# Two-layer window attention beside causal attention: rotary factors on raw projections, norms afterwards on GpSimd, a packed first tile in layer 1

## The chip, the cores and the metric

The kernel runs on all 8 cores of one Trainium2 chip. A core has five engines that run their own instruction streams in order: TensorE (PE, with its weight loads shown as PEld), VectorE (DVE), ScalarE (ACT), GpSimd (POOL) and SyncE (SP), which here only issues DMAs. Each core works on its own half of one sequence and exchanges nothing with the others. The metric is the device time of the slowest core in microseconds.

## The reference

Two independent blocks read the same x (4 sequences of 512 tokens, 128 features); their results are added. The first is causal attention with 8 heads of 16 features and a small additive bias. The second is a two-layer transformer with window attention (8 heads of 64 features, windows of 64 tokens that look one window back), in which q and k are divided by their norm per head and then rotated and scaled by position:

```python
q = l2norm(q) * qs
k = l2norm(k) * ksc
q, k = rotary_xpos(q, k)     # q*cos*scale + rotate_half(q)*sin*scale; k with 1/scale
o = local_attention(q, k, v) # softmax(8 * q k^T + mask) v, per window
x = x + o @ wo
h = layernorm(shift_token(x)) * lg + lb
h = h @ w1 + b1
a, g = jnp.split(h, 2, axis=-1)
x = x + (a * gelu(g)) @ w2 + b2
```

The norm is one number per head and token, and rotation is linear, so that the norm may be applied before or after the rotation.

## The kernel before, in words

A core holds 512 tokens as four tiles of 128, of which 320 are its own. The window part works on three tiles (t = 1, 2, 3) in each of two layers, numbered n = 0 to 5: 0 to 2 are layer 0, 3 to 5 are layer 1. Tiles 0 and 3 need only their second window of 64 tokens as queries. The feed-forward part runs in two chunks of tokens (192 and 128). Everything is float32 except the causal part's q and k, which are split into three bfloat16 parts each. These parts go out to DRAM (`spill`) and come back stacked in `stq` and `stk`, so that one matmul of depth 100 gives a product of float32 accuracy.

One text table, `ORDER`, holds some 240 steps. Every engine walks through that table and does its own share of each step, so that the table sets the order on each engine, and semaphores tie the engines together. A star on a step moves its elementwise work to the other of two possible engines. PSUM has eight banks: two (`HELD`) for the q and k projections of window tiles, five in a ring for everything else, and `acc`, the causal part's output sum.

The steps of a window tile n, and of its half w (0 is q, 1 is k), with the lines of the profile:

- `qkv n w`: PE projects xs with `Wf` into a held bank (L1124); ACT squares it into `sq` (L818).
- `sums n`, `log n`, `newton n`: DVE sums the squares (L968) and clamps them (`ssc`, L970); ACT takes ln and exp(-0.5 ln) (L779, L781); DVE does one Newton step in three small instructions (L976, L978, L981, the last writes `rn`, the inverse norm).
- `norm n w`: DVE multiplies the held bank with `rn` into `qkn` (L990); the bank is free after this.
- `cos n w` on DVE (`qkn` times a table into `qk`, L1003) and `sin n w` on POOL (`qkn` with its halves exchanged, times a table, into `rs`, L551); `add n w` on POOL (L536) adds the two in `qk`.
- `ropeT n w`: PE transposes `qk` (L1186); ACT, or DVE where starred, copies the result to `bdq` (q, block by block) and `kT`.
- `score n w` (here w is the window): PE; DVE takes the row maxima `wmx` (L1023); `exp` on ACT (L833); `weights`: DVE takes reciprocals (L1032) and DVE or POOL multiplies (L608); `wT`, `pv`: PE; then `wo`, `centre`, `var`, `rstd` (POOL L739 raises to -0.5), `mlp`, `w2`, the latter five in two chunks.

The tables of cos and sin, multiplied with the layer's scales, are made on POOL in the step `tables` (L521) from `rq`, which a DMA brings.

The causal part: `mqkv w` projects q and k, `split w` and DVE's `rest` (L961) make the three parts, and SP's `spill_out` and `spill_in` (L640, L648) send them out and bring them back. `mmax g k` (10 steps for each group g of four heads) gives row maxima (DVE L1086), `mmaxT` transposes those and adds them as rows of `stq`, then `mexp g k` (11 per group) gives exponentials (ACT L870), `mpv` sums them with v into `acc`, `mcopy` copies `acc` to `oraw`, `mden` spreads the row sums with a matmul and DVE takes their reciprocal (L1103), and `mscale` (POOL L744) multiplies. `outx`, `out0` and `out` collect all results in one bank per chunk.

In the prologue DVE takes the statistics of x, POOL raises the variance to -0.5 (L707), and `clear` zeroes `bdq` (L710) on POOL.

## Time and profile before

| what | value |
|---|---|
| median of 3 runs | 121.92 us |
| the three runs | 122.12, 121.92, 117.43 us |
| the profiled execution, its own time | 117.99 us |
| its span (first to last instruction, slowest core) | 116.2 us |
| spans of the eight cores | 114.7 to 116.2 us |
| PE busy | 94.6 us, 81% |
| DVE busy | 90.7 us, 78% |
| ACT busy | 67.5 us, 58% |
| POOL busy | 54.6 us, 47% |
| DMA queue, share of 16 engines | 26.7% |

All times inside an execution are microseconds from the start of the span. The span is 1.8 us shorter than the execution's own time. "Busy" adds up the instructions of one engine; matmuls are pipelined, so that for PE it is the time covered by matmuls. A wait is told by its releaser, the instruction whose semaphore came last.

### The profile page before, as it was taken

Reading aid. Unit: us, or ns where it says so; the run is one execution under the profiler, and the core shown is the slowest. Engines: PE = TensorE matmul, PEld = TensorE weight load, DVE = VectorE, ACT = ScalarE, POOL = GpSimd, SP = SyncE. Lnnn points to the kernel's source line nnn. Section 1 sums busy time; section 2 is a strip of 40 time slices with the busy share of each in tenths; the row PEclk is TensorE's granted clock in tenths of the full one; section 3 lists DMA queues with packets and bytes.
Section 4 is the critical chain, followed back from the end, with each engine's and each line's share of the span. In section 5 each row is a group of like instructions: output and inputs, shape, how many; then the busy total and the mean of one; then the engine's idle time right before and its main releaser. Section 6 shows DMA issues by size and latency. Waiting matters only on the chain.

```text
span 116.2 us, 2379 instructions; the slowest of 8 cores (114.7 to 116.2 us)
## 1 busy us (share of the span) xinstructions
PE 94.6 (81%) x753; PEld 68.2 (59%) x753; DVE 90.7 (78%) x197; ACT 67.5 (58%) x192; POOL 54.6 (47%) x55
## 2 busy tenths in 40 slices
PE   0019969889368599899999998697789999999991
PEld 0004324854237488677884954253567779979990
DVE  0477699994998974999987979999996988418922
ACT  4002425854786908636408999755989995293410
POOL 4280747589579403784001174695891030830200
PEclk9999999967999999999999999999999999999999
DMA  2999998256378300000000100030000010000002
GB/s 75 213 252 280 307 328 286 65 139 136 102 179 166 92 1 0 0 6 0 0 0 6 46 8 0 0 90 8 0 0 3 6 24 21 0 6 0 0 0 56
DMA packets 5198, 8.43 MB, mean 73 GB/s; under 512 B 855, under 2 KB 3551, under 8 KB 5087
## 3 DMA queue, kind: packets, MB, share of 16 engines
q1 hardware_dynamic: 5187, 8.29, 26.7%
q8 instruction: 6, 0.10, 0.3%
q14 instruction: 5, 0.04, 0.1%
HBM read 6.37 MB, written 0.85 MB: 62 GB/s over the span
## 4 chain that ended last, share of the span: by engine, by line
PE 50%; DVE 26%; ACT 8%; issue 8%; DMA 3%; POOL 3%; DVEq 0%; ACTq 0%; POOLq 0%
PE ps L1124 42%; DVE ss L968 5%; ACT pw L833 4%; DVE qk L1003 3%; PE ps L1213 3%; DVE rn L981 3%; DMA xtok<-in_x 3%; DVE qkn L990 3%; ACT sq L818 3%; DVE wmx L1023 2%; PE acc L1124 2%; PE ps L1186 2%; DVE pw L608 2%; POOL qk L536 1%; DVE vpe L889 1%
## 5 line engine op out<-in xcount | busy, mean ns | idle before, releaser
L1124 PE MATMUL ps<-Wf,xs 128*128 128x512 f32 x36 | 21.6, 710 | 3.2 <-DVE qkn L990 1.8
L551 POOL TENSOR_TENSOR rs<-qkn,rt 128x512 f32<-128x512 f32 x12 | 16.0, 1343 | 7.6 <-DVE qkn L990 4.7
L536 POOL TENSOR_TENSOR qk<-qk,rs 128x512 f32<-128x512 f32 x12 | 16.3, 1357 | 7.0 <-DVE qk L1003 7.0
L833 ACT ACTIVATE pw<-ps,wmx 128x128 f32<-128x128 f32 x40 | 14.1, 371 | 6.0 <-DVE wmx L1023 6.0
L818 ACT ACTIVATE sq<-ps 128x512 f32<-128x512 f32 x12 | 7.1, 597 | 11.4 <-PE ps L1124 11.3
L1124 PE MATMUL ps<-cb 128*128 128x128 bf16 (+2 forms) x58 | 12.7, 244 | 0.7 <-ACT bdq L812 0.7
L1003 DVE TENSOR_TENSOR qk<-qkn,rt 128x512 f32<-128x512 f32 x12 | 13.0, 1087 | 0.0
L1086 DVE TENSOR_REDUCE mmx<-ps 128x1 f32<-128x512 f32 (+2 forms) x20 | 11.5, 626 | 0.1
L1124 PEld LDWEIGHTS ps<-Wf,xs 128*128 128x128 f32 x36 | 6.8, 220 | 8.2 <-issue 8.1
L1124 PEld LDWEIGHTS ps<-kT,bdq 128*128 128x128 f32 x80 | 10.4, 191 | 2.0 <-issue 1.7
L1124 PE MATMUL ps<-kT,bdq 128*128 128x128 f32 x80 | 10.6, 276 | 1.0 <-ACT kT L752 1.0
L870 ACT ACTIVATE pm<-ps 128x320 f32<-128x320 f32 (+1 forms) x22 | 9.7, 490 | 3.0 <-PE ps L1124 2.1
L968 DVE TENSOR_REDUCE ss<-sq 128x8 f32<-128x512 f32 x12 | 8.0, 682 | 4.3 <-ACT sq L818 4.3
L1186 PE MATMUL ps<-cf,qk 128*128 128x128 f32 x48 | 8.1, 294 | 2.7 <-POOL qk L536 2.5
L1186 PEld LDWEIGHTS ps<-cf,qk 128*128 128x128 f32 x48 | 5.6, 148 | 7.3 <-POOL qk L536 5.3
L608 POOL TENSOR_TENSOR pw<-pw,wrec 128x512 f32<-128x512 f32 x3 | 3.1, 1039 | 13.2 <-DVE wrec L1032 13.2
L757 ACT ACT_TABLE_LOAD x6 | 7.7, 1283 | 1.8 <-POOL vl L697 1.7
L833 ACT ACTIVATION_READ_ACCUMULATOR pw<-ps,wmx 128x1 f32 x40 | 8.4, 209 | 0.0
L739 POOL TENSOR_TENSOR rl<-vl,mhalf 128x2 f32<-128x2 f32 (+1 forms) x4 | 2.5, 639 | 11.8 <-DVE vl L1051 11.8
L990 DVE TENSOR_TENSOR qkn<-ps,rn 128x512 f32<-128x512 f32 x12 | 7.9, 685 | 0.2
L858 ACT ACTIVATE gl<-ps,sm 128x192 f32<-128x192 f32 (+3 forms) x12 | 4.6, 393 | 5.9 <-PE ps L1124 5.9
L1023 DVE TENSOR_REDUCE wmx<-ps 128x4 f32<-128x512 f32 x10 | 6.9, 685 | 1.3 <-PE ps L1124 1.3
(114 smaller groups left out, 214.7 us busy)
## 6 DMA issues: line engine op xcount, KB each, us to landing
lay<-in_layers SPq DMA_DIRECT2D x2, 789.0 KB, 10.0
ve<-va SPq DMA_DIRECT2D x8, 128.0 KB, 2.3
Wf<-in_wqkv SPq DMA_DIRECT2D x3, 256.0 KB, 5.7
Wf<-in_wqkv SPq DMA_DIRECT2D x1, 768.0 KB, 9.9
stk<-spill SPq DMA_DIRECT2D x6, 128.0 KB, 4.0
stq<-spill SPq DMA_DIRECT2D x6, 96.0 KB, 3.4
...
```

Of the source, the lines that this page charges most:

```text
L536: eng.tensor_tensor(qk[:, b, hs, :], qk[:, b, hs, :], rs[:, b, hs, :], ALU.add).then_inc(s_qk[w], 1)
L551: eng.tensor_tensor(rs[:, b, hs, :].rearrange("p h (a d) -> p h a d", a=2), qkn[:, b, hs, :].rearrange("p h (a d) -> p h a d", a=2)[:, :, ...
L818: act.activation(sq[:, n % 2, FH * w:FH * w + FH, :], bank(st, 0).rearrange("p (h d) -> p h d", h=FH), ACT.Square)\
L833: act.activation(pw[:, b, w, c, :], src[:, P * c:P * c + P], ACT.Exp, bias=wmx[:, b, k:k + 1], accum_out=wsum[:, b, k:k + 1])\
L870: act.activation(pm[:, k % NPM, 0:wd], bank(st, 0)[:, 0:wd], ACT.Exp).then_inc(s_pm, 1)
L968: dve.tensor_reduce(ss[:, b, hs], sq[:, b, hs, :], AX.X, ALU.add).then_inc(s_ss, 1)
L990: dve.tensor_tensor(qkn[:, b, hs, :], bank(("qkv", n, w), 0).rearrange("p (h d) -> p h d", h=FH), rn[:, b, hs].rearrange("p (h a) -> p h a ...
L1003: dve.tensor_tensor(qk[:, b, hs, :], qkn[:, b, hs, :], rt[:, l, 2 * w, i:i + 1, :].to_broadcast([P, FH, FD]), ALU.mult)\
L1023: dve.tensor_reduce(wmx[:, b, NP * w:NP * w + NP], src, AX.X, ALU.max, negate=True)\
L1086: dve.tensor_reduce(mmx[:, hs[0]:hs[-1] + 1, I - TILE0], src, AX.X, ALU.max, negate=True)\
L1124: return pe.matmul(o, a, b, start=start, stop=stop)
L1186: i = pe.transpose(o[:, P * c:P * c + P], qk[:, n % 2, h:h + 2, :].rearrange("p h d -> p (h d)"), identf)
```

## The change

The change touches the following parts.

- `norm`, `cos`, `sin`, `add` become `rot`, `add`, `norm`. `rot n w` is two DVE instructions that read the raw projection in PSUM: times cos into `qk` (L1045 of the changed file) and, with halves exchanged, times sin into `rs` (L1050). `add` and `norm` then work in `qk` in SBUF, unstarred on POOL and starred on DVE. `qkn` is gone; the held bank is free after `rot`.
- Tile 3 is packed: its q and k for the 64 tokens that are needed are projected by two matmuls of 64 columns into the two halves of the partitions of one bank, so that `sq`, `sums`, `rot`, `add`, `norm` and `ropeT` run once and not twice. Its tables come with a DMA of their own (`pk`, 96 KB), and `tables 1` becomes six instructions.
- `mden`: ACT takes ln and exp(-ln) of the row sums (128x320 each), and two DVE instructions do a Newton step in place of the reciprocal.
- `rstd` on PE becomes a transpose in place of a matmul with the identity.
- `mqkv 0` and its parts run on the 384 columns that are used, not on 512.
- `warm k n`: n matmuls of 512 columns on a zeroed bfloat16 tile `spin` into `acc`, 32 in all (12 and 4 ahead of the first real ones, then 5, 4, 2 and 5 in layer 0).
- SP's sending and bringing of the parts become steps (`put`, `get`) of their own in the table.
- The table `ORDER` is written anew.

```diff
-xn 0, xT 0, clear, xn 1, xcopy 0, geo, sums 0, xcopy 1, newton 0, tables 0, qkv 0 0, qkv 0 1, sin 0 0,
+warm 0 12, put 0 0, xn 0, warm 1 4, xT 0, xn 1, xT 1, geo, qkv 0 0, xcopy 0, xcopy 1, sums 0, qkv 0 1, mqkv 0,
...
             if kind == "qkv":
                 w = u[2]
-                return (s_qkn, 2 * a + w + 1) if w < 2 else (s_va, a + 1)
+                return (s_rs, 2 * a + w + 1) if w < 2 else (s_va, a + 1)
...
             eng.tensor_tensor(
-                rs[:, b, hs, :].rearrange("p h (a d) -> p h a d", a=2),
-                qkn[:, b, hs, :].rearrange("p h (a d) -> p h a d", a=2)[:, :, ::-1, :],
-                rt[:, l, 2 * w + 1, i:i + 1, :].rearrange("p h (a d) -> p h a d", a=2)
-                .to_broadcast([P, FH, 2, FD // 2]), ALU.mult).then_inc(s_rs, 1)
+                qk[:, b, hs, :], qk[:, b, hs, :],
+                rn[:, b, hs].rearrange("p (h a) -> p h a", a=1).to_broadcast([P, FH, FD]),
+                ALU.mult).then_inc(s_qk[w], 1)
...
-                elif kind == "sin" and not starred(st):
-                    sin(pool, st)
-                elif kind == "add" and starred(st):
+                elif kind == "add" and not starred(st):
                     add(pool, st)
+                elif kind == "norm" and not starred(st):
+                    norm(pool, st)
...
+                elif kind == "mden":
+                    g = st[1]
+                    table(EXP_LOG)
+                    act.wait_ge(*filled(st, 0))
+                    if g:
+                        act.wait_ge(s_mrec, g)
+                    act.activation(mr0[:, :], bank(st, 0)[:, 0:OWN], ACT.Ln).then_inc(s_mln, 1)
+                    act.wait_ge(s_mln, g + 1)
+                    act.activation(mr0[:, :], mr0[:, :], ACT.Exp, scale=-1.0).then_inc(s_mr0, 1)
...
-                    dve.tensor_tensor(qk[:, b, hs, :], qkn[:, b, hs, :],
+                    dve.tensor_tensor(qk[:, b, hs, :], src.rearrange("p (h d) -> p h d", h=FH),
                                       rt[:, l, 2 * w, i:i + 1, :].to_broadcast([P, FH, FD]), ALU.mult)\
-                        .then_inc(s_rc, 1)
...
+                        .then_inc(s_rc, 1 + packed(n))
+                    if n >= 2:
+                        dve.wait_ge(s_sum[w], parts(n - 2, w))
+                    dve.tensor_tensor(
+                        rs[:, b, hs, :].rearrange("p h (a d) -> p h a d", a=2),
+                        src.rearrange("p (h a d) -> p h a d", h=FH, a=2)[:, :, ::-1, :],
+                        rt[:, l, 2 * w + 1, i:i + 1, :].rearrange("p h (a d) -> p h a d", a=2)
+                        .to_broadcast([P, FH, 2, FD // 2]), ALU.mult).then_inc(s_rs, 1 + packed(n))
...
-                        i = mm(bank(st, 0)[:, k * wd:k * wd + wd], rl[0:wd, slot:slot + 1].to_broadcast([wd, P]),
-                               identf[0:wd, 0:wd])
+                        i = pe.transpose(bank(st, 0)[:, k * wd:k * wd + wd], rl[0:wd, slot:slot + 1].to_broadcast([wd, P]),
+                                         identf[0:wd, 0:wd])
```

The first place is DVE in layer 0, from the first inverse norm on. Before, it stands like this (`rna` and `rn` are the Newton step, `rest` belongs to the split):

```order
L976 TENSOR_TENSOR rna<-rn 128x16
L978 SCALAR_TENSOR_TENSOR rna<-rna,ssc 128x16
L981 SCALAR_TENSOR_TENSOR rn<-rna,rn 128x16
L990 TENSOR_TENSOR qkn<-ps,rn 128x512
L915 COPY xs<-ps 64x256
L990 TENSOR_TENSOR qkn<-ps,rn 128x512
L1003 TENSOR_TENSOR qk<-qkn,rt 128x512
L961 TENSOR_TENSOR rest<-ps,part 128x512
L968 TENSOR_REDUCE ss<-sq 128x8 x2
L970 TENSOR_SCALAR ssc<-ss 128x16
L1003 TENSOR_TENSOR qk<-qkn,rt 128x512
```

The same place of the changed kernel:

```order
L1007 TENSOR_TENSOR rest<-ps,part 128x384
L1045 TENSOR_TENSOR qk<-ps,rt 128x512
L1050 TENSOR_TENSOR rs<-ps,rt 128x512
L1045 TENSOR_TENSOR qk<-ps,rt 128x512
L1050 TENSOR_TENSOR rs<-ps,rt 128x512
L1007 TENSOR_TENSOR rest<-ps,part 128x512
L1024 TENSOR_TENSOR rna<-rn 128x16
L1026 SCALAR_TENSOR_TENSOR rna<-rna,ssc 128x16
L1032 SCALAR_TENSOR_TENSOR rn<-rna,rn 128x16
L1045 TENSOR_TENSOR qk<-ps,rt 128x512
L1050 TENSOR_TENSOR rs<-ps,rt 128x512
L566 TENSOR_TENSOR qk<-qk,rs 128x512
```

The four products of tile 0 now stand ahead of the Newton step, and wait for the tables and not for the norm; an add (L566) has come to DVE.

The second place is POOL in layer 0, from the tables on. Before:

```order
L521 TENSOR_TENSOR rt<-rq 128x2x3x32 x2
L551 TENSOR_TENSOR rs<-qkn,rt 128x512
L536 TENSOR_TENSOR qk<-qk,rs 128x512
L551 TENSOR_TENSOR rs<-qkn,rt 128x512
L536 TENSOR_TENSOR qk<-qk,rs 128x512
L551 TENSOR_TENSOR rs<-qkn,rt 128x512
L725 TENSOR_TENSOR part<-rest,part 128x512
L536 TENSOR_TENSOR qk<-qk,rs 128x512
```

The changed kernel, down to the multiplication of the softmax weights (L634):

```order
L543 TENSOR_TENSOR rt<-rq 128x2x3x32 x2
L566 TENSOR_TENSOR qk<-qk,rs 128x512
L578 TENSOR_TENSOR qk<-qk,rn 128x512
L749 TENSOR_TENSOR part<-rest,part 128x384
L578 TENSOR_TENSOR qk<-qk,rn 128x512 x3
L749 TENSOR_TENSOR part<-rest,part 128x512
L566 TENSOR_TENSOR qk<-qk,rs 128x512 x2
L634 TENSOR_TENSOR pw<-pw,wrec 128x512
```

Twelve products and sums of layer 0 have become three sums and four norms; the third part of the causal k (the second L749) stands behind the norms of tile 1.

The third place is PE between the output projection of layer 1 (`wo`) and the layer norm's mean (`xa` times `cf`). Before:

```order
L1124 MATMUL ps<-oT,lay 128x128 x4
L1124 MATMUL ps<-stq,stk 128x256
L1124 MATMUL ps<-cb 128x128
L1124 MATMUL ps<-stq,stk 128x256
L1124 MATMUL ps<-cb 128x128
L1124 MATMUL ps<-xa,cf 128x192
```

The changed kernel:

```order
L1180 MATMUL ps<-oT,lay 128x128 x4
L1180 MATMUL ps<-xa,cf 128x192
L1180 MATMUL ps<-stq,stk 128x128
L1180 MATMUL ps<-cb 128x128
```

Two of the three exponential steps that stood behind `wo` have moved ahead of the last `pv`; the third stays between the two means.

## Rows read from the trace of the kernel before

**Rows 1.** The page's head and its line of busy times.

```profile
span 116.2 us, 2379 instructions; the slowest of 8 cores (114.7 to 116.2 us)
...
PE 94.6 (81%) x753; PEld 68.2 (59%) x753; DVE 90.7 (78%) x197; ACT 67.5 (58%) x192; POOL 54.6 (47%) x55
```

**Rows 2.** Stretches: from:to, length, busy by engine, granted clock, DMA.

```profile
14.10:42.90 28.80, 22.20 (x129) 14.37 (x130) 25.66 (x49) 17.64 (x52) 18.33 (x15) 0.94 0.58 155
42.90:62.20 19.30, 18.68 (x179) 14.45 (x178) 16.91 (x39) 9.33 (x29) 6.85 (x7) 1.00 0.00 1
62.20:86.50 24.30, 20.80 (x154) 13.26 (x154) 22.26 (x45) 20.34 (x47) 15.77 (x13) 1.00 0.08 19
86.50:98.70 12.20, 12.20 (x156) 9.62 (x156) 10.34 (x18) 10.45 (x45) 2.36 (x3) 1.00 0.05 13
98.70:105.80 7.10, 6.97 (x69) 6.23 (x67) 2.65 (x9) 4.24 (x9) 3.93 (x4) 1.00 0.01 2
```

**Rows 3.** Timeline: start, length, engine, line, operation, [idle before, releaser].

```profile
12.02 2.09 POOL L521 TENSOR_TENSOR rt<-rq 128x384 f32<-128x384 f32 x3 [3.49 <-DMA rq<-in_rope]
...
42.94 0.69 DVE L1023 TENSOR_REDUCE wmx<-ps 128x4 f32<-128x512 f32 x1 [0.48 <-PE ps L1124]
45.27 0.18 DVE L1032 RECIPROCAL wrec<-wsum 128x4 f32<-128x4 f32 x1 [1.64 <-ACT pw L833]
```

**Rows 4.** Groups by line and shape: busy us, mean ns, idle before.

```profile
L536 POOL TENSOR_TENSOR qk<-qk,rs 128x512 f32<-128x512 f32 x12 | 16.3, 1357 | 7.0 <-DVE qk L1003 7.0
L551 POOL TENSOR_TENSOR rs<-qkn,rt 128x512 f32<-128x512 f32 x12 | 16.0, 1343 | 7.6 <-DVE qkn L990 4.7 <-issue 2.9
...
L1003 DVE TENSOR_TENSOR qk<-qkn,rt 128x512 f32<-128x512 f32 x12 | 13.0, 1087 | 0.0
...
L968 DVE TENSOR_REDUCE ss<-sq 128x8 f32<-128x512 f32 x12 | 8.0, 682 | 4.3 <-ACT sq L818 4.3
L990 DVE TENSOR_TENSOR qkn<-ps,rn 128x512 f32<-128x512 f32 x12 | 7.9, 685 | 0.2
...
L608 DVE TENSOR_TENSOR pw<-pw,wrec 128x512 f32<-128x512 f32 x7 | 5.4, 770 | 0.2
...
L981 DVE SCALAR_TENSOR_TENSOR rn<-rna,rn 128x16 f32<-128x16 f32 x6 | 4.9, 811 | 0.2
...
L1103 DVE RECIPROCAL mrec<-ps 128x320 f32<-128x320 f32 x2 | 4.3, 2153 | 0.3 <-PE ps L1124 0.3
...
L976 DVE TENSOR_TENSOR rna<-rn 128x16 f32<-128x16 f32 x6 | 1.0, 172 | 0.0
```

**Rows 5.** Timeline: POOL and DVE instructions that meet.

```profile
21.36 1.30 POOL L536 TENSOR_TENSOR qk<-qk,rs 128x512 f32<-128x512 f32 x1 [0.77 <-DVE qk L1003]
...
21.57 1.13 DVE L981 SCALAR_TENSOR_TENSOR rn<-rna,rn 128x16 f32<-128x16 f32 x1
...
66.46 1.27 POOL L551 TENSOR_TENSOR rs<-qkn,rt 128x512 f32<-128x512 f32 x1 [2.92 <-issue]
66.51 0.68 DVE L990 TENSOR_TENSOR qkn<-ps,rn 128x512 f32<-128x512 f32 x1
```

**Rows 6.** Timeline of SP and PE: the last stacks are asked for; the first maxima.

```profile
34.65 3.92 SPq L648 DMA_DIRECT2D stk<-spill  x3
...
44.97 0.38 PE L1124 MATMUL ps<-stk,stq 97*128 97x512 bf16 x1
```

**Rows 7.** Timeline of the end of layer 1: exponential, table load, rstd, first gelu.

```profile
101.53 0.60 ACT L870 ACTIVATE pm<-ps 128x512 f32<-128x512 f32 x1 [2.12 <-PE ps L1124]
...
104.44 0.93 PE L1124 MATMUL ps<-cf,rl 96*128 96x96 f32 x6
...
106.77 0.42 ACT L858 ACTIVATE gl<-ps,sm 128x192 f32<-128x192 f32 x1 [1.58 <-PE ps L1124]
```

**Rows 8.** Timeline of PE: first projections, and those of tile 1.

```profile
8.75 3.75 PE L1124 MATMUL ps<-Wf,xs 128*128 128x512 f32 x4 [0.56 <-DVE xs L915]
...
16.70 2.81 PE L1124 MATMUL ps<-Wf,xs 128*128 128x512 f32 x6 [0.79 <-DVE xs L915]
```

**Rows 9.** Spans and granted clock of single cores, and of a die.

```profile
core 1: 116.2 us, clock 0.985
...
die 0 (median of its cores): 115.4 us, clock 0.999
```

235 lines of the change are left out of this document (140 added, 95 removed).

## The prediction, made before the changed kernel ran

> **What bounds the kernel now.** I read the page's totals first: PE is busy for 94.6 us of 116.2, DVE for 90.7, ACT for 67.5, POOL for 54.6 [rows 1]. No engine is full over the whole span, so I cut the span at events that all engines pass and read the busy times by stretch [rows 2]. From 14.1 to 42.9 (window attention of layer 0) DVE is the fullest, 25.66 of 28.8 us, with PE at 22.2. From 42.9 to 62.2 (causal maxima, feed-forward of layer 0) PE fills 18.68 of 19.3. From 62.2 to 86.5 (projections of layer 1 among causal exponentials) DVE fills 22.26 of 24.3, PE 20.8, ACT 20.34. From 86.5 to 105.8 PE is full: 12.2 of 12.2, then 6.97 of 7.1. So DVE sets the pace in the first and third stretch and PE in the others. What the change takes from DVE counts only in the first and third, and there only until the next fullest engine takes over.
>
> The groups by shape tell why DVE is slow there [rows 4]. A product with one operand in PSUM (L990) takes 0.685 us each time. The product of two SBUF operands (L1003) takes 1.087 in the mean, and the last Newton instruction on 16 columns (L981) takes 0.811 where its neighbour of the same size takes 0.172 (L976). The timeline shows the reason: L981 starts 0.2 us after a POOL sum and ends as that sum ends, after 1.13 us, while a PSUM product that starts 0.05 us after a POOL product takes 0.68 as ever [rows 5]. A DVE instruction with two SBUF operands waits here until POOL's instruction is over.
>
> This is weighed against the Trainium skill, page "SBUF — State Buffer", section "SBUF: two separate sides": DVE and GpSimd share a pair of ports under an exclusive lock, and a DVE instruction with two SBUF inputs is in that contention. By that rule the ten sums and norms that the new table puts on DVE would each stand behind a POOL instruction wherever they meet one; that is rival B below, and the trace agrees that such waits occur.
>
> **The change part by part.** The sum is made against the profiled execution: span 116.2, time 117.99, so 1.8 us lie around the span. The median of the runs shown is 121.92, 3.9 above it, the lowest 117.43. I forecast an execution like the profiled one.
>
> *Start, until 14.1.* The cleared tile moves behind POOL's powers, PE gets 16 filler matmuls ahead of its first work, and x is transposed before the projections. I cost all of it at nothing, because the first rotary product waits for the tables, which wait for their DMA until 12.02 and take 2.09 us on POOL, until 14.1 [rows 3]. The fillers may halve the first projections: four passes took 3.75 us at the start, six took 2.81 at 16.7 [rows 8]. That is up to 1.9 us, all ahead of 14.1 and so covered; if the tables came earlier, it would count.
>
> *Layer 0 on DVE, 14.1 to 42.9.* From the first rotary product to the row maximum of the last tile's first window (the reduction at 42.94 [rows 3]) DVE will do, by the means of [rows 4]: 12 rotary products from PSUM at 0.685 (8.2 us); 5 sums and norms with two SBUF operands at 0.77, taken from the nearest one, L608, which has some waits in it (3.9); 4 sums of squares at 0.682 (2.7) and 3 maxima at about the same (2.1); one rest of the split (0.7) and two copies (1.4); three Newton steps of three at 0.172 (1.5), since few POOL instructions stand beside them; three weight products with reciprocals at 0.94 (2.8); small ones, 0.8. That is 24.1 us. Before, it was 25.66 in the same stretch, with 3.1 idle. The chain behind the last projection is shorter: before, a norm (0.685), a POOL product (1.34) and a POOL sum (1.36) stood between the inverse norm and PE; now one norm does, on POOL (bounded by the same kind of instruction, 1.34 to 1.36) or on DVE (0.77), and the rotary products run beside the sums of squares. So I keep 1.8 us of idle, for the first scores and for the last tile's copy of keys. 14.1 + 24.1 + 1.8 = 40.0, against 42.9: **2.9 gained**. Bounds: 1.0 if each of the 5 meets a POOL instruction, 4.3 if the idle falls to 0.4.
>
> *Causal maxima, 42.9 to 62.2.* PE's first maxima now stand right behind the last tile's first scores, before the other work of tiles 1 and 2; before, DVE waited 1.64 us there, at 45.27 [rows 3]. But PE has only 0.6 us of idle [rows 2], and `rstd` as a transpose takes at most 0.3 off. **0.5 gained**, bounds 0 and 0.9.
>
> *Layer 1's projections, 62.2 to 86.5.* DVE loses 6 norms at 0.685 (4.1), 6 cosines at 1.087 (6.5), one sum of squares (0.7), and of three Newton steps most of the waits, 3 x (0.811 - 0.172) = 1.9, of which I take 1.5, as POOL falls from 12 instructions to 5 here. It gains 10 rotary products (6.9) and 3 sums and norms (2.3). 22.3 - 12.8 + 9.2 = 18.7. PE loses only the 4 transposes of the tile's keys: the two packed matmuls have as many columns to stream as the two they replace. I take 0.6 for those and 0.2 for `rstd`: 20.0. ACT loses a square and half of the copies, about 1.2: 19.1. PE is now the fullest, at 20.0. Three engines this near to each other won't overlap without gaps: DVE left 2.0 idle before, I leave 2.4. 24.3 - 22.4 = **1.9 gained**. Bounds: 0.8, and 4.3 with PE full.
>
> *Rest of layer 1, 86.5 to 105.8.* Here PE is full and loses about 0.4 by `rstd`. But ACT was busy for 10.45 of 12.2 and gets two exponentials that came later before (0.6 each, as the one at 101.53 [rows 7]) and ln and exp of 128x320, each bounded by that 0.6 from above and by nothing below; I take 0.9 for both: 12.55, 0.35 over the stretch. DVE gets rid of 2.15 us per reciprocal (L1103 [rows 4]) for two PSUM instructions of about 0.5, off the path. **0.0 gained**, bounds -1.2 and 1.0. At the end the second pair of ln and exp stands ahead of the table load, so the first gelu comes about 0.9 later than it would, relative to what precedes it (now at 106.77 [rows 7]). PE's `outx` steps, which stand behind the first three `mlp` steps, hide it; without them it costs 0.9.
>
> *Clock.* The slowest core has a granted clock of 0.94 in the first stretch [rows 2], where PE falls to the lower level for some 3 us, and ends 0.8 us behind the die's median [rows 9]. Such a fall comes on some cores only. I take half: **0.4 gained**, bounds 0 and 0.8.
>
> Sum: 2.9 + 0.5 + 1.9 + 0.0 + 0.4 = 5.7; span 110.5, time 112.3.
>
> **The rivals.**
>
> *A, the forecast:* 112.3. *C, everything overlaps:* layer 0 gives 4.3, maxima 0.9, projections 3.5, the end 0.4, clock 0.4: 9.5, time 108.5. For it speaks that DVE is relieved in both stretches where it is the fullest; against it that PE and ACT have only 3.5 and 4 us of air in the third.
>
> *B, DVE and POOL stand in each other's way:* 8 of the sums and norms on DVE (5 and 3) take 0.6 us more each, and POOL's norms, on which PE waits directly now, are held up as long. Layer 0 gives nothing then, the projections 0.1, and with the maxima and the clock 1.0 is left: 117.0. For it speaks L1003 at 1.087; against it that POOL has 7 instructions in place of 12 in layer 0, and that 22 of the DVE instructions now read PSUM.
>
> *D, the tables are the bound:* rotary products can't start before 14.1, and DVE has nothing else by then, so that the first tile gains nothing over before, when it did its norms in that time. Layer 0 gives 0: 115.2. Against it: the second and third tile don't depend on this.
>
> *E, the other side, late stacks:* the third part of k stands on POOL behind both norms of tile 1, which wait for that tile's Newton step, and SP has six loads to issue behind it (the last three took 3.92 us and ended at 38.6 [rows 6]). PE's first maxima, at 44.97 before, are due at about 40.2 now, and PE waits in order. By the walk above the third part is ready at about 29 and the last stack lands at about 38. Each us past 40.2 costs one; it turns into slower by over 2% at 48.3, ten later than the walk.
>
> **How the numbers follow.** A 0.60, C 0.15, B 0.14, D 0.06, E 0.05. Time 112.3. All bounds at once give 106.7 and 117.4; leaving out a tenth on each side gives 108.4 to 116.2. An execution as far above the profiled one as the median was (3.9) would come to 116.2, the range's upper end. About 2% is what a measurement of this kernel can tell from no change. Faster by over 2% means below 115.6: A, C and D, 0.81. Within it: B, 0.14. Slower: E, 0.05.
>
> **What the profile of the changed kernel would show.** Rotary products at 0.69 us whether POOL runs or not (if 1.1, the reading of PSUM operands is wrong); the last tile's first maximum in layer 0 at about 40 and `mmaxT` at about 59; POOL below 45 us busy; the packed projection as long as before on PE; DVE below PE in the stretch before the scores of layer 1; ACT nearly full around the softmax of layer 1; no DVE or PE wait on the stacks. The prediction is wrong if DVE sums and norms take over 1.2 in the mean, if PE waits for `stk`, or if PE's granted clock falls in the stretches that PE fills, where 3 us at half clock cost 1.5.

## The result, and the profile after

The changed kernel takes 111.67 us (median of 4, 110.05 to 112.38). The kernel before, run beside it, takes 119.68 (median of 4, 117.41 to 122.12), and the ratio is 0.943 with a 95% interval from 0.938 to 0.948. (The medians take all executions; the ratios leave out the slow ones, which are the two of before above 121 us, where one half of the chip ran at a lower clock than the other, and the changed kernel's 111.88 and 112.38, which are over 1.5% above its fastest.) So the ratio flatters the change a little: 111.67 beside the 117.42 of before's other two is 0.951. A later series gave 111.85 beside 117.38. By these medians the change gains 5.5 to 5.8 us, faster by over 2%, and 112.3 was forecast.

The profiled execution took 111.88 us with a span of 110.1. The page's head and busy line, which answer to [rows 1]:

```profile
span 110.1 us, 2427 instructions; the slowest of 8 cores (106.4 to 110.1 us)
...
PE 99.8 (91%) x775; PEld 70.9 (64%) x775; DVE 80.9 (73%) x204; ACT 67.6 (61%) x196; POOL 38.1 (35%) x48
```

DVE lost 9.8 us of busy time and POOL 16.5. PE is now the fullest by far, but 10.3 of its 99.8 us are fillers. New is the spread: the cores lay within 1.5 us of each other, and now within 3.7. The spans and granted clocks of some cores, beside [rows 9]:

```profile
core 0: 106.4 us, clock 1.000
...
core 5: 110.1 us, clock 0.969
...
core 7: 108.7 us, clock 0.984
```

To compare the kernels without the spread I cut a core of each that kept its full clock at six points: the start of layer 0 (the first rotary product after; before, 14.10 as in [rows 2], which on this core is no event, as its first norm starts at 14.35), last tile's first row maximum in layer 0, transposed causal maxima, window maximum `score 3 1`, first centred hidden row of layer 1, last row out. The columns are those of [rows 2]. Core 0 before, span 114.7:

```profile
14.10:41.47 27.37, 20.08 (x130) 13.49 (x131) 25.70 (x46) 17.18 (x50) 18.85 (x14) 1.00 0.61 162
41.47:59.78 18.31, 17.71 (x178) 14.31 (x177) 16.18 (x36) 8.51 (x27) 6.85 (x7) 1.00 0.00 1
59.78:83.76 23.98, 20.95 (x151) 12.77 (x150) 21.73 (x47) 20.37 (x47) 14.53 (x12) 1.00 0.08 19
83.76:103.69 19.93, 19.29 (x226) 15.91 (x224) 13.70 (x28) 15.43 (x57) 7.55 (x7) 1.00 0.04 9
```

Core 0 after, span 106.4:

```profile
13.45:38.37 24.92, 21.85 (x139) 14.58 (x139) 21.70 (x49) 17.26 (x50) 9.90 (x9) 1.00 0.83 188
38.37:56.60 18.23, 17.38 (x179) 13.87 (x177) 16.57 (x36) 8.83 (x28) 7.59 (x11) 1.00 0.01 2
56.60:75.23 18.63, 17.90 (x139) 11.39 (x141) 16.67 (x46) 17.18 (x41) 6.10 (x6) 1.00 0.10 24
75.23:95.10 19.87, 19.73 (x229) 16.19 (x221) 12.66 (x31) 15.95 (x62) 6.75 (x7) 1.00 0.04 9
```

By the end of layer 0 3.1 us are gained (41.47 against 38.37). Of these 0.9 lie in the start, as DVE's first work on a held bank begins at 13.45 in place of 14.35, and 2.2 in layer 0 itself (27.12 from there, then 24.92). The causal maxima gain 0.1, the projections of layer 1 5.35, the rest 0.1; from 103.69 and 95.10 to the span's end it is 11.0 and 11.3, a loss of 0.3. The slowest core after, core 5, in the same stretches:

```profile
15.29:41.94 26.65, 24.47 (x141) 16.80 (x140) 21.79 (x49) 17.33 (x50) 9.88 (x9) 0.91 0.68 152
41.94:60.17 18.23, 17.37 (x179) 13.87 (x177) 16.57 (x37) 8.84 (x28) 7.57 (x11) 1.00 0.01 2
60.17:78.81 18.64, 17.92 (x139) 11.36 (x141) 16.68 (x46) 17.19 (x41) 6.10 (x5) 1.00 0.10 24
78.81:98.67 19.86, 19.73 (x229) 16.19 (x221) 12.65 (x30) 15.94 (x62) 6.73 (x7) 1.00 0.04 9
```

From 41.94 on it is the twin of core 0, to 0.01 us a stretch. All of its 3.57 us are lost earlier, in two pieces: its first rotary product starts 1.84 later, and its granted clock falls. From slowest core to slowest core only 1.0 is gained by the end of layer 0 (42.94 [rows 3] against 41.94).

The first piece. DVE's timeline of core 0 and then core 5, the key-weight steps `geo` (L979 to L990) and what follows:

```profile
10.13 0.18 DVE L986 TENSOR_TENSOR wgd<-sm,wgeo 128x24 f32<-128x24 f32 x1
...
10.35 0.18 DVE L990 TENSOR_TENSOR Wk<-Wk,wgd 128x24 f32<-128x24 f32 x1
10.57 0.82 DVE L971 COPY xT<-ps 128x128 f32<-128x128 f32 x3
```

```profile
10.49 2.08 POOL L543 TENSOR_TENSOR rt<-rq 128x384 f32<-128x384 f32 x3 [2.16 <-DMA rq<-in_rope]
10.58 0.95 DVE L986 TENSOR_TENSOR wgd<-sm,wgeo 128x24 f32<-128x24 f32 x1
...
11.56 0.51 DVE L990 TENSOR_TENSOR Wk<-Wk,wgd 128x24 f32<-128x24 f32 x1
12.10 0.82 DVE L971 COPY xT<-ps 128x128 f32<-128x128 f32 x3
```

On core 0 the last of the steps starts with POOL's table products (10.35) and is not held up. On core 5 the steps start 0.45 later, run into those products, and 0.36 us of work takes 1.5; the copies of x, PE's main projections and the rotary products behind them all come later. The tables themselves are done at 12.5 or 12.6 on both cores, 1.0 and 2.7 us before they are needed. By the page "SBUF — State Buffer" of the Trainium skill, section "SBUF: two separate sides", the shared port pair is an exclusive lock that is kept for a whole instruction. The trace agrees: 0.95 in place of 0.18. The prediction used that rule for the sums and norms, and not here.

The second piece. Granted clock of core 5 in short stretches:

```profile
14.00:20.00 6.00, 6.00 (x18) 3.04 (x17) 5.13 (x13) 2.60 (x6) 1.96 (x2) 0.76 0.93 318
20.00:28.00 8.00, 8.00 (x36) 4.28 (x35) 7.86 (x17) 5.83 (x12) 4.83 (x6) 1.00 0.64 125
28.00:36.00 8.00, 6.14 (x50) 5.17 (x47) 6.59 (x17) 6.08 (x28) 3.08 (x3) 1.00 0.88 157
36.00:41.00 5.00, 4.68 (x35) 4.18 (x36) 2.97 (x7) 3.42 (x9) 0.00 (x0) 0.66 0.31 61
```

The early fall is covered but for 0.1 us; the fall to 0.66 (in part at 1.2 GHz in place of 2.4) costs 1.6 us, as PE is what the last tile waits for there. It comes after a stretch in which PE stood idle for 1.9 of 8 us. That alone does not explain it: core 0 stood idle for 2.0 in the same 8 us behind its own start, and kept its clock. Four of the eight cores fell somewhere in layer 0.

### The profile page after: what moved, and what is told of

Read it like the earlier page. It is cut to its first block, busy times and chain, and to the rows that moved or that the text cites. A ratio compares the mean times of both kernels' runs of the same rounds, so it can differ in the third digit from the quotient of the medians.

```text
span 110.1 us, 2427 instructions; the slowest of 8 cores (106.4 to 110.1 us)
## 1 busy us (share of the span) xinstructions
PE 99.8 (91%) x775; PEld 70.9 (64%) x775; DVE 80.9 (73%) x204; ACT 67.6 (61%) x196; POOL 38.1 (35%) x48
## 4 chain that ended last, share of the span: by engine, by line
PE 64%; DVE 17%; ACT 10%; issue 7%; ACTq 0%; DVEq 0%
PE ps L1180 45%; PE acc L1180 10%; ACT pw L868 5%; PE ps L1282 5%; DVE ss L1015 2%; PE ps L1255 2%; ACT pm L905 2%; DVE rs L1050 2%; DVE wmx L1072 2%; DVE qk L1045 1%; PE ps L1332 1%; PE ps L1197 1%; DVE wgd L986 1%; DVE gl L1116 1%; DVE xT L971 1%
## 5 line engine op out<-in xcount | busy, mean ns | idle before, releaser
L1180 PE MATMUL ps<-Wf,xs 128*128 128x512 f32 (+1 forms) x36 | 18.0, 631 | 0.5 <-issue 0.5
L868 ACT ACTIVATE pw<-ps,wmx 128x128 f32<-128x128 f32 x40 | 14.1, 370 | 4.0 <-DVE wmx L1072 3.9
L1180 PE MATMUL ps<-cb 128*128 128x128 bf16 (+2 forms) x58 | 12.8, 248 | 0.4 <-ACT va L776 0.4
L578 POOL TENSOR_TENSOR qk<-qk,rn 128x512 f32<-128x512 f32 x7 | 7.7, 1103 | 12.0 <-DVE rn L1032 12.0
L634 POOL TENSOR_TENSOR pw<-pw,wrec 128x512 f32<-128x512 f32 x5 | 5.2, 1039 | 18.0 <-DVE wrec L1081 17.9
L1180 PE MATMUL acc<-spin 128*128 128x512 bf16 x32 | 10.3, 481 | 1.2 <-DVE spin L922 1.2
L566 POOL TENSOR_TENSOR qk<-qk,rs 128x512 f32<-128x512 f32 x5 | 6.3, 1268 | 10.5 <-DVE rs L1050 8.3
L1180 PEld LDWEIGHTS ps<-Wf,xs 128*128 128x128 f32 (+1 forms) x36 | 6.0, 193 | 4.8 <-issue 4.3
L1180 PEld LDWEIGHTS acc<-spin 128*128 128x128 bf16 x32 | 3.7, 119 | 6.6 <-issue 4.2
L1180 PE MATMUL ps<-hc,lay 128*128 128x192 f32 (+3 forms) x48 | 7.8, 305 | 0.0
L1045 DVE TENSOR_TENSOR qk<-ps,rt 128x512 f32<-128x512 f32 x11 | 7.5, 685 | 0.0
L1050 DVE TENSOR_TENSOR rs<-ps,rt 128x512 f32<-128x512 f32 x11 | 7.5, 680 | 0.0
```

What stands on the lines that cost most here:

```text
L566: eng.tensor_tensor(qk[:, b, hs, :], qk[:, b, hs, :], rs[:, b, hs, :], ALU.add).then_inc(s_sum[w], 1)
L578: eng.tensor_tensor(qk[:, b, hs, :], qk[:, b, hs, :], rn[:, b, hs].rearrange("p (h a) -> p h a", a=1).to_broadcast([P, FH, FD]), ALU.mult) ...
L868: act.activation(pw[:, b, w, c, :], src[:, P * c:P * c + P], ACT.Exp, bias=wmx[:, b, k:k + 1], accum_out=wsum[:, b, k:k + 1])\
L1045: dve.tensor_tensor(qk[:, b, hs, :], src.rearrange("p (h d) -> p h d", h=FH), rt[:, l, 2 * w, i:i + 1, :].to_broadcast([P, FH, FD]), ALU.m ...
L1050: dve.tensor_tensor(rs[:, b, hs, :].rearrange("p h (a d) -> p h a d", a=2), src.rearrange("p (h a d) -> p h a d", h=FH, a=2)[:, :, ::-1, : ...
L1180: return pe.matmul(o, a, b, start=start, stop=stop)
```

## The experiments

All are made from the changed kernel. They were run in four series, each beside the kernel before: e0 to e3 (before 117.38), e4, e5, e6 and e8 (117.51), e7, e9 and e10 (117.29), and e11 (117.69). Across series the ratios are the better guide, as medians there differ by up to 0.4 us for the same kernel; that of e0, flattered as above, makes the gains over the changed kernel look small. Besides times I use two things that single times can't show: the stretches above, of which those behind layer 0 are equal to 0.02 us on nearly all cores of a kernel, and how many core executions had a mean granted clock below 0.99.

Lines are numbered one or two further in some of them, as the table of steps is a line longer. The range of first rotary products is that of the eight profiled cores.

| kernel | median us | ratio to before | interval | first rotary product | below 0.99 |
|---|---|---|---|---|---|
| changed (e0_after) | 111.85 | 0.945 | 0.941 to 0.948 | 13.8 to 15.7 | 16 of 48 |
| e1_no_fillers | 112.34 | 0.949 | 0.944 to 0.954 | 14.6 to 16.8 | 8 of 40 |
| e2_recip | 111.43 | 0.948 | 0.945 to 0.950 | 13.5 to 16.1 | 13 of 48 |
| e3_unpacked | 113.14 | none | | 13.5 to 14.6 | 14 of 48 |
| e4_tables_wait | 110.22 | 0.938 | 0.935 to 0.941 | 13.5 to 14.6 | 12 of 48 |
| e5_start_chain | 110.54 | 0.942 | 0.939 to 0.946 | 13.1 to 14.5 | 26 of 48 |
| e6_short_start | 111.91 | 0.953 | 0.951 to 0.956 | 14.3 to 16.1 | 26 of 40 |
| e7_pool_l1 | 111.99 | none | | 13.9 to 15.6 | 13 of 32 |
| e8_old_order | 115.36 | 0.980 | 0.976 to 0.984 | 14.0 to 15.2 | 18 of 48 |
| e9_clear_late | 109.15 | 0.932 | 0.928 to 0.935 | 12.8 to 14.7 | 3 of 48 |
| e10_fill_gap | 109.17 | 0.931 | 0.929 to 0.934 | 13.3 to 14.2 | 1 of 40 |
| e11_together | 109.03 | 0.927 | 0.924 to 0.931 | 12.9 to 14.1 | 0 of 40 |

(One execution of e1, at 119.97, and one of e11, at 121.03, are left out of the counts. For e3 and e7 no ratio of this kind was formed; by the medians they are at 0.964 and 0.955.)

### The changed kernel again: e0_after

> The changed kernel once more, as the yardstick for the other runs on this chip. Every theory expects what was measured: 0.94 of the kernel before, 110 to 112 us, with the cores' spans spread over 3 to 4 us (106.4 to 110.1 in the first profile), all of that spread made before the last row maximum of layer 0.

It came out so: 0.945, spans of 106.9 to 110.5, and the stretches behind layer 0 the same on all cores.

### The fillers away: e1_no_fillers

```diff
-warm 0 12, put 0 0, xn 0, warm 1 4, xT 0, xn 1, xT 1, geo, qkv 0 0, xcopy 0, xcopy 1, sums 0, qkv 0 1, mqkv 0,
+put 0 0, xn 0, xT 0, xn 1, xT 1, geo, qkv 0 0, xcopy 0, xcopy 1, sums 0, qkv 0 1, mqkv 0,
...
-warm 4 2, warm 5 5, ropeT 1 0, sums 2, score 0 1, v 2, ...
+ropeT 1 0, sums 2, score 0 1, v 2, ...
```

> All 32 filler matmuls taken out, nothing else changed. Theory 'hidden', that of the prediction: the rotary tables or VectorE set the pace of layer 0 either way, 0 to 0.5 us difference from the changed kernel, and the first projections take about 0.86 us per pass again without harm. Theory 'fillers in the way': in the slowest core's profile the chain runs through 6.3 us of fillers at the start and 3.4 later, so that without them it is 1 to 2 us faster. Theory 'fillers keep the clock': without them the projections of layer 0 run at half clock for longer and the slowest core is 1 to 3 us slower, with the last row maximum of layer 0 later than 42.

By the medians it is 0.5 us slower, by the ratios 0.5 as well, though the intervals overlap. The mean span of cores at a clock of 0.99 or more goes from 107.15 to 107.84. So 32 matmuls of nothing are worth about half a microsecond, and all of it comes from the start: without them the first projections take 3.62 us on seven of the eight cores, and the first rotary product starts 4.0 us after the copy of x on four, in place of 2.9 to 3.2. The later 16 cost something. From the first rotary product to the last tile's first maximum core 0 needs 24.57 in place of 24.92, as do five others to 0.02:

```profile
15.59:40.16 24.57, 19.84 (x125) 12.97 (x124) 21.70 (x50) 17.16 (x50) 9.89 (x9) 1.00 0.75 164
```

Nor do the fillers, where they stand, keep the clock: 8 of 40 core executions fall below 0.99 without them and 16 of 48 with them. The first theory has the size, the second is right for the later fillers, the third fails.

### The reciprocal back on DVE: e2_recip

```diff
-                    dve.scalar_tensor_tensor(out=sums, in0=sums, scalar=-1.0, in1=mr0[:, :],
-                                             op0=ALU.mult, op1=ALU.mult).then_inc(s_mrt, 1)
...
+                    dve.reciprocal(mrec[:, :], bank(st, 0)[:, 0:OWN]).then_inc(s_mrec, 1)
```

(ACT's `mden` step, its Ln and Exp, goes with it.)

> The reciprocal of 128x320 row sums back on VectorE (2.15 us each) in place of ln and exp on ScalarE and two VectorE instructions. The prediction's theory: off the path, within 0.5 us of the changed kernel, as VectorE has over 6 us of air in the stretch before the end of layer 1. Rival: at the very end the second reciprocal delays VectorE's work on the gates by 2.15 - 1.0, so that it is 0.5 to 1.2 us slower; or, the other way, ScalarE's table load moves ahead and it is 0.5 us faster.

The last two stretches are 19.87 and 11.4 on its cores, as in the changed kernel. The edit is worth nothing that shows in either direction (0.948 and 0.945), and the 0.3 us lost at the end are not its doing; whose they are stayed open.

### The packed tile undone: e3_unpacked

```diff
-    return n >= NTW and n % NTW == 0
+    return False
...
-mlp 0 0 2, mmax 1 8, centre 0 1, w2 0 0, var 0 1, mmax 1 9, qkv 3 0, mmaxT, rstd 0 1, sums 3, rot 3 0, log 3,
+mmax 1 7, mlp 0 0 1, mlp 0 0 2, mmax 1 8, centre 0 1, w2 0 0, var 0 1, mmax 1 9, qkv 3 0, qkv 3 1, mmaxT,
+rstd 0 1, sums 3, rot 3 0, rot 3 1, log 3, qkv 3 2, add 3 0, add 3 1, v 3*, ...
```

(`norm 3 1` and `ropeT 3 1` come back in the same way.)

> Tile 3 unpacked: q and k projected, squared, rotated, summed, normed and transposed apart, 128 tokens each, with tables as in layer 0. The prediction's theory: packing takes 0.7 us off VectorE's sums, 1.4 off its rotary products and 0.6 off TensorE, nothing off the projection itself; unpacked is 0.6 to 1.5 us slower. Rival, from the trace of the changed kernel: the two 64-column matmuls run side by side (four passes in 1.08 us where two whole matmuls took 1.9), so that unpacked is 1.5 to 2.5 us slower.

The stretch of layer 1's projections takes 20.03 to 20.05 on all eight cores, against 18.64, and no other stretch moves: the packing is worth 1.41 us, of the 5.35. That lies in the range of the prediction's theory, but the rival's mechanism is there too: PE's timeline shows a part that the prediction denied. The first tile's q and k together, four passes, packed (changed kernel, core 0) and then unpacked (e3_unpacked, core 2):

```profile
55.88 1.08 PE L1180 MATMUL ps<-Wf,xs 128*64 128x512 f32 x4 [0.53 <-issue]
```

```profile
56.17 1.96 PE L1177 MATMUL ps<-Wf,xs 128*128 128x512 f32 x4 [0.53 <-issue]
```

Each of the packed matmuls has half the output rows (128*64), and two of them, on the two column halves, take the time of one: 1.08 for four against 1.96, 0.9 us of the 1.41. By the page "TensorEngine Tiling (Array Packing)" of the Trainium skill, "Key Properties", tiles of the array run their matmuls in parallel. The trace agrees, with half the time.

### Operations or sequence: e8_old_order

```diff
-warm 0 12, put 0 0, xn 0, warm 1 4, xT 0, xn 1, xT 1, geo, qkv 0 0, ...
+xn 0, xT 0, clear, xn 1, xcopy 0, geo, sums 0, xcopy 1, newton 0, tables 0, qkv 0 0, qkv 0 1,
+rot 0 0, xT 1, rot 0 1, log 0, qkv 0 2, add 0 0, norm 0 0, mqkv 0, put 0 0, ...
```

> The changed kernel's operations in the sequence of the kernel before: rotary products where the norms stood, norms right behind each sum on POOL, spills and loads of the stacks in their old places, no fillers; the packed tile, the transposed rstd and the reciprocal by exp and log stay. Theory 1, the data flow brings the gain and the new sequence adds little: 112.5 to 114.5 us, with the stretch of layer 1's projections within 1 us of the changed kernel's 18.6. Theory 2, each brings about half: 114.5 to 116. Theory 3, the sequence brings it: 116 or more, ratio to before of 0.98 or above, since then DVE's rotary products wait for PE or DVE's saved time becomes idle time in its place. The packed tile alone is worth 1.4 us in any of them (from e3_unpacked).

115.36: theory 2 by the time, though the ratio's interval spans theory 3's 0.98. The new operations in the old sequence bring 2.15 of the 5.8 us between 117.5 and 111.7, the new sequence with its fillers 3.65. That is for this one old sequence; others were not tried. Its core 0 in layer 1:

```profile
59.55:80.96 21.41, 19.49 (x140) 11.71 (x141) 15.20 (x44) 18.86 (x44) 9.76 (x10) 1.00 0.09 22
80.96:101.05 20.09, 19.80 (x229) 16.10 (x225) 12.74 (x29) 15.47 (x60) 7.40 (x7) 1.00 0.03 8
```

DVE is relieved (21.73 to 15.20), more than in the changed kernel (16.67), but PE stands idle for 1.9 of 21.4 us; in the changed kernel it is 0.7 of 18.6. (Four cores of e8 need 22.5 to 22.9, at a mean clock of 0.985.) Taking work off DVE alone left the time to be collected. The maxima take 18.32 as before, so the 0.1 there comes from the sequence.

### Sums and norms of layer 1 all on POOL: e7_pool_l1

```diff
-mexp 0 10, log 5, add 4 1*, mexp 1 0, ... sums 5, add 5 0*, mexp 1 1,
-norm 4 1*, mexp 1 2, ... score 3 1, add 5 1*, exp 3 1, norm 5 1*, rows, ...
+mexp 0 10, log 5, add 4 1, mexp 1 0, ... sums 5, add 5 0, mexp 1 1,
+norm 4 1, mexp 1 2, ... score 3 1, add 5 1, exp 3 1, norm 5 1, rows, ...
```

> The changed kernel with all eleven sums and norms of layer 1 on POOL; five of them were on DVE, at 0.688 us each. Nothing else moves. Theory 1, which operands an instruction has decides, and DVE's share keeps PE fed: on POOL a norm takes 1.04 to 1.1 us and a sum 1.27, so that each of the three or four that stand right ahead of a transpose of PE comes 0.4 us later and those of one tile also queue behind each other; the stretch of layer 1's projections goes from 18.64 to 19.5 to 21 us and the time rises by 0.8 to 2.3 us. Theory 2, PE is full there and has the air: the stretch stays within 0.3 us of 18.64 and the time within 0.4 us.

The stretch takes 19.00 on every core, 0.36 more: under theory 1's bound and just above theory 2's, and the median of 111.99 is within theory 2's. The sharing of this work matters little. The groups by shape of the changed kernel show its prices:

```profile
L578 POOL TENSOR_TENSOR qk<-qk,rn 128x512 f32<-128x512 f32 x7 | 7.7, 1103 | 12.0 <-DVE rn L1032 12.0
L1045 DVE TENSOR_TENSOR qk<-ps,rt 128x512 f32<-128x512 f32 x11 | 7.5, 685 | 0.0
...
L566 POOL TENSOR_TENSOR qk<-qk,rs 128x512 f32<-128x512 f32 x5 | 6.3, 1268 | 10.5 <-DVE rs L1050 8.3 <-DVE qk L1045 2.2
...
L566 DVE TENSOR_TENSOR qk<-qk,rs 128x512 f32<-128x512 f32 x6 | 4.0, 688 | 0.0
L578 DVE TENSOR_TENSOR qk<-qk,rn 128x512 f32<-128x512 f32 x4 | 2.8, 688 | 0.1
```

No sum or norm on DVE was held up by POOL: 688 ns in the mean is their bare duration. That is no sign that the two engines get along. In the new sequence such a pair hardly meets: on core 0 it happens once in ten, and there it is POOL, which comes second, that takes 1.47 us in place of 1.04:

```profile
68.62 0.69 DVE L566 TENSOR_TENSOR qk<-qk,rs 128x512 f32<-128x512 f32 x1
68.75 1.47 POOL L578 TENSOR_TENSOR qk<-qk,rn 128x512 f32<-128x512 f32 x1 [3.18 <-DVE rn L1032]
```

### The tables wait for the key weights: e4_tables_wait

```diff
                 elif kind == "tables":
                     pool.wait_ge(s_rope, 16)
+                    pool.wait_ge(s_geo, 6)
                     rope_tables(pool, st[1])
```

> The changed kernel with one more wait: POOL's table products start only once DVE's short key-weight steps (geo, L979 to L990) are done. Theory 1, the table products set the spread between cores: in the changed kernel the time from the first rotary product to the last tile's first maximum is 24.92 us on every core that keeps its clock, and that product starts anywhere from 13.4 to 16.1, late on those cores where geo's steps of 0.17 us take up to 0.95 beside POOL's products. Then the first rotary product starts at 13.3 to 14.3 on every core here, L986 takes 0.18 on all of them, and the median falls by 0.5 to 1.6 us to 110.2 to 111.3. Theory 2, the spread comes from falls of the granted clock alone: the first rotary product spreads as before and the time stays at 111.5 to 112. Theory 3, the wait makes the tables late: they end 0.3 to 0.6 us later where geo is late, and the time is the same or up to 0.5 us longer.

Theory 1 holds in the main: 110.22, 1.5 us under the changed kernel by the medians and 0.7 by the ratios, the step of L986 (L987 here) takes 0.18 on every core, and no first rotary product is later than 14.6. Two are later than the 14.3 of theory 1 (14.5 and 14.6). On these two the tables came late by their DMA, and DVE waited for them; on core 0 they ended at 14.61:

```profile
12.52 2.09 POOL L543 TENSOR_TENSOR rt<-rq 128x384 f32<-128x384 f32 x3 [4.63 <-DMA rq<-in_rope]
```

DVE and POOL on a core that was late by its first transposes (core 4, second transposes at 8.6):

```profile
10.85 0.18 DVE L987 TENSOR_TENSOR wgd<-sm,wgeo 128x24 f32<-128x24 f32 x1
11.07 0.18 DVE L991 TENSOR_TENSOR Wk<-Wk,wgd 128x24 f32<-128x24 f32 x1
11.28 0.82 DVE L972 COPY xT<-ps 128x128 f32<-128x128 f32 x3
...
14.17 0.68 DVE L1046 TENSOR_TENSOR qk<-ps,rt 128x512 f32<-128x512 f32 x1
```

```profile
11.43 2.09 POOL L543 TENSOR_TENSOR rt<-rq 128x384 f32<-128x384 f32 x3 [2.96 <-DMA rq<-in_rope]
```

The steps take 0.18 again and here the tables are done 0.6 us before they are needed. A wait added on an engine with air made the kernel faster.

### The start fillers: e6_short_start and e5_start_chain

e6 has only the first edit, e5 both and e4's wait:

```diff
-warm 0 12, put 0 0, xn 0, warm 1 4, xT 0, xn 1, ...
+warm 0 9, put 0 0, xn 0, xT 0, xn 1, ...
...
-clear, rot 0 0, ... put 0 2, tables 0, get 0 0, rot 0 1, ...
+rot 0 0, ... put 0 2, tables 0, clear, get 0 0, rot 0 1, ...
```

> The changed kernel with 9 filler matmuls at the start in place of 16, the 16 later ones kept. Theory 1, the start fillers stand in the way: PE's first transpose at 5.6 to 6.0 on every core in place of 6.0 to 7.5, but the second transposes wait for DVE's steps beside the clearing (1.76 us) and stay at 8.0 to 9.0, so the time falls by 0 to 0.5 us only. Theory 2, they pay by the clock: the first projections' four passes go from 1.95 us to more, up to 3.75 as before the change, and the time rises by 0.3 to 1.0 us.

> As e4_tables_wait, and the cleared tile (1.80 us on POOL at 6.3) moves behind the tables, and 9 fillers stand at the start in place of 16. Theory 1: DVE's normalising step beside the clearing took 1.76 us in place of 0.86, and the sixteen fillers ended between 6.2 and 7.5, after x's first part was ready at 5.6; with both gone the second transposes start at 7.3 to 8.0 in place of 8.1 to 9.1, and the first rotary product at 12.6 to 14.1, when the tables are ready; the time is 0.5 to 1 us below e4_tables_wait, 109.5 to 110.8. Theory 2, the tables' landing decides (10.2 to 12.0 us, and 2.1 us of products behind it): nothing over e4_tables_wait, within 0.3 us of it. If the fillers are what keeps the clock up in the first 16 us, a granted clock below 1 stands there on more cores than in the changed kernel (two or so of eight) and the time rises by 0.3 to 0.8.

In e6 nine start fillers are no better than none: 26 of 40 core executions have a mean clock below 0.99, more than in e1 without any, and even where it stays above, the first projections are slow. PE's timeline of e6, core 5, then of the changed kernel, core 7:

```profile
1.18 4.02 PE L1181 MATMUL acc<-spin 128*128 128x512 bf16 x9 [1.18 <-DVE spin L923]
...
8.82 3.62 PE L1181 MATMUL ps<-Wf,xs 128*128 128x512 f32 x4
```

```profile
1.18 5.68 PE L1180 MATMUL acc<-spin 128*128 128x512 bf16 x16 [1.18 <-DVE spin L922]
...
9.16 1.96 PE L1180 MATMUL ps<-Wf,xs 128*128 128x512 f32 x4
```

With sixteen the four passes take 1.96 us, with nine 3.62, the figure of e1 and near the 3.75 of before [rows 8]. Nine can be enough when the projections follow sooner: in e5 they take 1.95 to 1.98 on the three cores where they start by 7.78, and 3.01 to 3.70 on the five others, from 7.82 on. (The granted clock that the stretches show is 1.00 from 8 to 12 us on both cores; the passes' own duration says otherwise, and which is right stays open.) So e6 falls under its theory 2, though by the medians it only equals the changed kernel: the mean span of cores with a clock of 0.99 or more is 1.1 us up (108.25), while its slowest cores are no slower. e5 repairs the rest of the start and comes out level with e4, not below it, as the last sentence of its forecast has it: 26 of 48 core executions fall below 0.99, against 12. Its slowest spans are even 0.4 us shorter in the mean (108.1 and 108.5), but its times lie 2.5 us above the slowest span, and e6's 2.4, where those of all other kernels lie 1.8. What fills that no view shows.

### The cleared tile behind the tables, all fillers kept: e9_clear_late

```diff
-clear, rot 0 0, ... put 0 2, tables 0, get 0 0, rot 0 1, ...
+rot 0 0, ... put 0 2, tables 0, clear, get 0 0, rot 0 1, ...
```

> As e4_tables_wait, with the cleared tile behind the tables, and all fillers kept. Theory 1, sixteen fillers keep the granted clock at 1 from 8 to 16 us, and nine do not (e5_start_chain and e6_short_start show 0.6 to 0.8 there on two to six cores of eight, e4_tables_wait on none): then the first rotary product starts at 13.1 to 14.2 and no core falls there; the time is 0.1 to 0.6 us below e4_tables_wait's 110.2. Theory 2, the tables' landing decides the start: within 0.2 us of e4_tables_wait.

109.15, below the range of its theory 1 by 0.5. In the changed kernel POOL's clearing holds up DVE's normalising of x, an instruction from SBUF to SBUF. POOL and DVE of the changed kernel's core 0:

```profile
6.28 1.80 POOL L733 MEMSET bdq<- 128x2048 f32 x1
...
6.72 1.76 DVE L952 TENSOR_SCALAR xn<-xtok,bag,rsx 128x128 f32<-128x128 f32 x3
```

On cores 0, 3 and 6 the three end 0.4 us after the clearing does, whether they began at 6.72, 7.22 or 7.27. On core 5, which starts them at 8.07, near the clearing's end at 8.33, they take 0.86, and so they do on all eight cores of e9. With the clearing gone the second transposes start at 7.8 in the mean of the cores in place of 8.5, and the first rotary product at 13.5 in place of 14.0. That explains half of the 1.1 us (0.8 by the ratios). The rest goes with the clock: only 3 of 48 core executions fall below 0.99, where e4 has 12. Why a start that is 0.5 us earlier should do that, no view tells.

### Fillers in PE's last gap: e10_fill_gap

```diff
-warm 4 2, warm 5 5, ropeT 1 0, sums 2, score 0 1, v 2, ...
+warm 4 2, ropeT 1 0, sums 2, score 0 1, v 2, ...
...
-..., norm 2 0*, wT 0 1, weights 1 0,
+..., norm 2 0*, wT 0 1, warm 5 5, weights 1 0,
```

(with e4's wait)

> As e4_tables_wait, but the five fillers of the last group move from behind the v projection of tile 1 to behind the transposes of tile 0's second window's weights, where PE stands idle for 1.16 us, from 33.4, before the last tile's transposes. Theory 1, the falls of the granted clock at 32 to 40 (three of eight cores in e4_tables_wait, 1.0 to 1.6 us each) follow that idle time: with it filled no core shows one, the last tile's first maximum comes 24.8 to 25.0 us after the first rotary product on every core, and the time falls by 0.5 to 1.2 us to 109.0 to 109.7. Theory 2, the falls come whatever PE does there: as many cores show one, and the time is within 0.3 us of 110.2. If the earlier fillers were the ones that held the clock, falls appear from 24 to 32 in their place, and the time rises by up to 1 us.

Theory 1: 109.17, one core execution of 40 below 0.99. PE's gap and the granted clock in e4_tables_wait, core 4:

```profile
34.91 0.66 PE L1256 MATMUL ps<-cf,qk 128*128 128x128 f32 x4 [1.16 <-DVE qk L578]
```

```profile
36.00:40.00 4.00, 4.00 (x32) 3.79 (x29) 1.74 (x4) 2.32 (x5) 0.00 (x0) 0.57 0.19 42
```

And in e10_fill_gap, core 1:

```profile
33.42 1.24 PE L1182 MATMUL acc<-spin 128*128 128x512 bf16 x5
34.75 0.66 PE L1257 MATMUL ps<-cf,qk 128*128 128x128 f32 x4
```

```profile
36.00:40.00 4.00, 4.00 (x58) 3.38 (x55) 2.65 (x6) 2.38 (x7) 0.00 (x0) 1.00 0.26 59
```

The fillers end as the transposes come ready, and PE does 58 matmuls in the four microseconds in place of 32. The gap is not the whole cause. It is open on every core of e4 and of the changed kernel, and in the profiles three of eight fell there in each, and one in e9; on one of e4's three, core 7, the clock had fallen at 31.6, ahead of the gap at 34.4, while PE was busy.

### All three: e11_together

> The three repairs together on the changed kernel: tables behind the key-weight steps, the cleared tile behind the tables, the last five fillers in the gap before the last tile's transposes. If they act in different places, as their traces say (the start of the rotary products on the one hand, the granted clock at 32 to 40 us on the other), no core's granted clock falls, the first rotary product starts at 12.8 to 14.2, and the time is 108.3 to 108.9 us. If both only trim the slowest core's same us, it stays at 109.1, where each alone came out.

109.03 us, ratio 0.927. All eight profiled cores keep a clock of 1.000 and lie between 105.8 and 107.2. By the median it stands next to the second forecast, 0.1 us under e9 and e10. But the kernel before was 0.4 us slower beside it than beside those two, by the ratios it is 0.5 us under them, and two marks of the first forecast are met: no clock falls, and the first rotary product starts at 12.9 to 14.1. Its interval overlaps those of e9 and e10, so that it stays open how far the repairs cure the same loss. It is the fastest version here, 2.0 us under the changed kernel by the ratios and 2.8 by the medians.

## Why the prediction was right, and where it was not

The time (112.3 against 111.67) and the side are right, but as a sum of terms that missed in opposite directions, and that they cancelled is luck. From slowest core to slowest core the span gained 1.0 by the end of layer 0, where 3.3 with the clock was forecast, and 5.3 in the projections of layer 1, where it was 1.9. The step that failed outright is the first: "the first rotary product waits for the tables". It did not hold even before, where the tables of [rows 3] were done at 14.11 and POOL's first rotary product waited for DVE's norm until 16.13:

```profile
16.13 1.27 POOL L551 TENSOR_TENSOR rs<-qkn,rt 128x512 f32<-128x512 f32 x1 [2.02 <-DVE qkn L990]
```

Term by term, forecast and measured on the undisturbed core:

- **Start, 0.** 0.9 gained on core 0 (14.35 to 13.45), nothing from slowest core to slowest core (15.30 to 15.29), and on neither for the reason given. The step "the first rotary product waits for the tables" failed, and with it "I cost all of it at nothing". In the changed kernel's first profile the tables are done at 12.1 to 13.6 and no core waits for them; DVE's own chain of copies, key weights and sums of squares sets the start. That chain is shortened by the fast first projections (1.96 in place of 3.75), and lengthened where the tables start at 10.0 to 10.9 and collide with `geo`. Undone in e4, the collision is 0.7 us by the ratios, 1.5 by the medians.
- **Layer 0, 2.9.** 3.1 by its end, but 0.9 of that is the start's. The stretch takes 24.92 in place of the 25.9 forecast, with DVE at 21.7 in place of 24.1 and idle for 3.2 in place of 1.8. The sum adds up durations, and as such it was right: those of core 0's DVE come to 24.5 us here. But DVE's instructions overlap when they follow at once (the first products, 0.68 each, start at 13.45, 14.05, 14.65 and 15.24), so that together they cover only 21.7. From slowest core to slowest core 1.0.
- **Causal maxima, 0.5.** 0.1: mis-sized. The first maxima did move up, but PE's 0.6 us of idle was not given back; 0.85 is left.
- **Projections of layer 1, 1.9.** 5.35: the term that was mis-sized most. Two things were wrong. PE's floor of 20.0 was 17.9, in part by the step "the two packed matmuls have as many columns to stream as the two they replace" (0.9 us by e3's rows; the rest is not accounted for), and the 2.4 us of idle that I left between three near engines was 0.7. e8 shows that the 2.4 would have been about right for the old sequence (1.9): I costed operations, and the table had been rewritten around them. Part of the 5.35 belongs to the next stretch, as the event that parts them is a DVE maximum that stood late before: measured at PE's first score matmul of tile 4 (83.46 before, 76.59 after in the timelines of the two cores), 3.7 us are gained ahead of it and 1.7 behind it. By that cut the 0.0 for the rest was too low as well.
- **Rest of layer 1, 0.0.** By the cut of the rows above 0.1 between the same events, then 0.3 lost at the end. The reciprocal edit is worth nothing, as forecast (e2).
- **Clock, 0.4 gained.** The sign failed. On the slowest core the mean clock of layer 0 is 0.91, after 0.94, and the falls cost 1.7 us (26.65 against 24.92), where before they cost 0.5 (27.64 from the first norm on core 1, 27.12 on core 0). "PE's granted clock falls in the stretches that PE fills" was named as a sign of being wrong, and from 36 to 41 it did.

Of the signs named: rotary products at 0.685, held. POOL below 45 us, held (38.1). DVE below PE before the scores of layer 1, held (16.7 and 17.9). PE wait for the stacks, none; rival E's mechanism did not occur. DVE's sums under 1.2, held (0.688), but not because the lock was absent: the sequence keeps the two engines apart, and where they meet, in the start and at 68.7, one stands. So rival B's price did not fall due, and its mechanism is real. ACT nearly full around the softmax of layer 1, held (11.9 of the 12 us from 76). The last tile's first maximum came at 38.4 on core 0 and 41.9 on core 5, and the transposed maxima at 56.6 and 60.2, on either side of the 40 and 59 named. Packed projection as long as before, failed.
